# Attention of layer 1 as one loop over the head pairs of two batches, with 64-column fillers between its steps

### Which function is being tuned?

```python
# reference(), cut: D = 1024, 16 heads of 64, x of 16 x 2048 x 1024
xn = _layernorm(x, axis=-1)
x = x + _L1_attn_ref(xn, Wq, Wk, Wv, Wo, xsa_scale) + _L1_ffn_ref(xn, W1, b1, W2, b2)
...
def _L1_attn_ref(x, Wq, Wk, Wv, Wo, xsa_scale):
    q, k, v = (proj(Wq), proj(Wk), proj(Wv))        # x W^T, split into heads
    scores = jnp.einsum('bhqd,bhkd->bhqk', q, k) * SCALE
    attn = jax.nn.softmax(scores, axis=-1)
    out = jnp.einsum('bhqk,bhkd->bhqd', attn, v)
    dot = jnp.sum(out * v, axis=-1, keepdims=True)
    v_norm_sq = jnp.sum(v * v, axis=-1, keepdims=True) + EPS
    out = out - xsa_scale * (dot / v_norm_sq) * v
    return jnp.einsum('bsd,ed->bse', out, Wo)       # heads joined again
```

### Which lines change?

Phase 3 runs once. Its loop has 1024 steps: 16 units (8 head pairs of each of two batches) of four blocks of 512 queries and 16 blocks of keys. Keys and queries are projected per unit, one unit ahead, and values per four units (one half of the heads of one batch). These projections, the transposes of the scaled values, the dots and the output matmuls become filler groups of 8 pieces. Each piece is two matmuls on 64 columns of the array, into the two halves of one bank; groups alternate between two banks, and VectorE takes all of them out. A plan deals the groups to windows of 16 steps. Only the values of the first four units and keys and queries of the first unit are projected ahead of the loop, and 16 output groups stand behind it. Key and query weights are loaded per unit; values and sums are copied in one instruction; the probabilities have 6 buffers instead of 8.

The core of the diff (the lines taken out are those of the listing above):

```diff
@@ -226,9 +226,8 @@
     end_phase(K)
     phase2(K)
     end_phase(K)
-    for bi in (0, 1):
-        phase3(K, bi)
-        end_phase(K)
+    phase3(K)
+    end_phase(K)
     phase4(K)
 
 
@@ -1089,394 +1088,411 @@
 
...
+NP = 6
+NU = 16
+NS = NU * 64
+NXH = 4
+
+def p3_plan(K):
+
+    K.wins = []
+    for m in range(64):
+        K.wins.append([])
+    for u in range(NU):
+        b, p = divmod(u, 8)
+        g = [("U", u, 0), ("U", u, 1)]
+        if p in (2, 3, 6, 7) and u < 14:
+            half = (u + 2) // 4
+            g += [("V", half, 8 * (p % 2) + t) for t in range(8)]
+        if u < 15:
+            g += [(c, u + 1, k) for k in range(4) for c in "KQ"]
+        if u in (8, 9):
+            g += [("W", 0, 16 * (u - 8) + t) for t in range(16)]
+        sizes = {2: (2, 0, 0, 0), 10: (3, 3, 3, 1), 18: (5, 5, 6, 2), 26: (7, 7, 7, 5)}[len(g)]
+        for c in range(4):
+            K.wins[4 * u + c], g = g[:sizes[c]], g[sizes[c]:]
+    K.wins[62] = [("W", 1, t) for t in range(8)]
+    K.wins[63] = [("W", 1, t) for t in range(8, 16)]
+    K.pro = [("V", 0, t) for t in range(16)] + [(c, 0, k) for k in range(4) for c in "KQ"]
+    K.F = {}
+    for g in K.pro:
+        K.F[g] = len(K.F)
+    for m in range(64):
+        if m >= 1:
+            K.F[("D", m - 1, 0)] = len(K.F)
+        for g in K.wins[m]:
+            K.F[g] = len(K.F)
+    K.F[("D", 63, 0)] = len(K.F)
+    K.tail = [("W", 1, t) for t in range(16, 32)]
+    for g in K.tail:
+        K.F[g] = len(K.F)
+
+def p3_pieces(K, i):
+
+    if i < 5:
+        return []
+    m, r = divmod(i - 5, 16)
+    if m > 63:
+        return []
+    if r == 0:
+        return [(("D", m - 1, 0), 0)] if m >= 1 else []
+    g = K.wins[m]
+    n = 8 * len(g)
+    span = 8 if m % 4 == 3 and len(g) <= 2 else 15
+    lo, hi = n * min(r - 1, span) // span, n * min(r, span) // span
+    return [(g[k // 8], k % 8) for k in range(lo, hi)]
...
+        K.xk = [sb(f"xk{i}_", [P, 4 * D], BF16) for i in range(6)]
+        K.wk = [sb(f"wk{i}_", [P, D], BF16) for i in (0, 1)]
+        K.wq = [sb(f"wq{i}_", [P, D], BF16) for i in (0, 1)]
+        K.wvT = sb("wvT", [P, 4 * D], BF16)
+        K.kT = [sb(f"kT{i}_", [P, 2048], BF16) for i in (0, 1)]
+        K.qT = [sb(f"qT{i}_", [P, 2048], BF16) for i in (0, 1)]
+        K.vk = sb("vk", [P, 6 * 2048], BF16)
+        K.uT = [sb(f"uT{i}_", [P, 2048], BF16) for i in (0, 1)]
+        K.at = sb("at", [P, 10 * 2048], BF16)
+        K.Pr = [sb(f"Pr{i}_", [P, D], BF16) for i in range(NP)]
+        K.utok = sb("utok", [P, 2048], BF16)
+        K.OD = sb("OD", [P, D], F32)
+        K.vsq = sb("vsq", [P, 512], F32)
...
+def p3_pe(K):
     pe, S, t = K.pe, K.S, K.nc.tensor
...
+    pe.wait_ge(S.nx_ld, 16)
+    t.matmul(bank(K, 5)[:, 0:1], K.ones[0:1, :], K.xsr[:], start=True,
              stop=True).then_inc(S.p_nx, 1)
...
+    pe.wait_ge(S.v_nx, 1)
+    for g in K.pro:
+        for j in range(8):
+            p3_pe_piece(K, g, j)
+    for i in range(NS + 6):
+        if i < NS:
+            u, qc, kt = i // 64, i // 16 % 4, i % 16
+            if i % 64 == 0:
+                pe.wait_ge(S.v_fe, K.F[("Q", u, 3)] + 1)
+            if i >= 2:
+                pe.wait_ge(S.a_ex, i - 1)
             b0 = 2 * (i % 2)
             for par in (0, 1):
                 rows = slice(par * 64, par * 64 + 64)
...
+                mm = t.matmul(bank(K, b0 + par), K.kT[u % 2][rows, kt * P:(kt + 1) * P],
+                              K.qT[u % 2][rows, qc * 512:(qc + 1) * 512], start=True, stop=True)
             mm.then_inc(S.p_qk, 1)
...
+        if LAG <= i < NS + LAG:
+            p3_pe_av(K, i - LAG)
+        for g, j in p3_pieces(K, i):
+            p3_pe_piece(K, g, j)
+    p3_pe_piece(K, ("D", 63, 0), 0)
+    for g in K.tail:
+        for j in range(8):
+            p3_pe_piece(K, g, j)
...
+def p3_pe_av(K, i):
     pe, S, t = K.pe, K.S, K.nc.tensor
...
+    u, kt = i // 64, i % 16
+    if kt == 0:
+        pe.wait_ge(S.v_od, i // 16)
+        pe.wait_ge(S.v_fe, K.F[("V", u // 4, 15)] + 1)
+    pe.wait_ge(S.a_ex, i + 1)
+    pr = K.Pr[i % NP]
+    for par in (0, 1):
+        t.matmul(bank(K, 4)[par * 64:par * 64 + 64, :], p3_vk(K, u, kt, par),
+                 pr[:, par * 512:(par + 1) * 512],
+                 start=kt == 0, stop=kt == 15, skip_group_check=True)
+    for par in (0, 1):
+        mm = t.matmul(bank(K, 5)[par * 64:par * 64 + 64, :], K.onesb[:],
+                      pr[:, par * 512:(par + 1) * 512],
+                      start=kt == 0, stop=kt == 15, skip_group_check=True)
+    mm.then_inc(S.p_av, 1)
...
+def p3_pe_piece(K, g, j):
+
+    pe, S, t = K.pe, K.S, K.nc.tensor
+    kind, u, n = g
+    f = K.F[g]
+    bk = 6 + f % 2
+    if j == 0:
+        pe.wait_ge(S.v_fe, f - 1)
+    o = bank(K, bk)
+    last = j == 7
+    for par in (0, 1):
+        hs = slice(par * 64, par * 64 + 64)
+        if kind in "KQ":
+            xb = p3_xk(K, u // 8, 4 * n)
+            pe.wait_ge((S.wk_ld if kind == "K" else S.wq_ld)[u % 2], 16 * (u // 2 + 1))
+            w = (K.wk if kind == "K" else K.wq)[u % 2]
+            mm = t.matmul(o[hs].rearrange("p (a b) -> p a b", a=4),
+                          w[:, j * P + par * 64:j * P + par * 64 + 64], xb[:, :, j, :],
+                          start=j == 0, stop=j == 7, skip_group_check=True)
+        elif kind == "V":
+            xb = p3_xk(K, u // 2, n)
+            pe.wait_ge(S.wv_ld, 16 * (u + 1))
+            wv = K.wvT.ap().rearrange("p (i j r) -> p i j r", i=4, j=8)
+            mm = t.matmul(o[hs].rearrange("p (a b) -> p a b", a=4),
+                          xb[:, n % 4, j, hs], wv[:, :, j, :],
+                          start=j == 0, stop=j == 7, skip_group_check=True)
+        elif kind == "U":
+            pe.wait_ge(S.v_ut, 2 * u + n + 1)
+            c = (8 * n + j) * P
+            mm = t.transpose(t16(K, bk, BF16)[hs, j * P:(j + 1) * P],
+                             K.utok[:, c + par * 64:c + par * 64 + 64], K.ident[:])
+        elif kind == "W":
+            tt, hf = n // 2, n % 2
+            pe.wait_ge(S.wo1_ld, 16)
+            pe.wait_ge(S.v_at, 32 if u == 0 else 61 + n // 8)
+            w = K.woT.ap().rearrange("p (i j r) -> p i j r", i=8, j=8)
+            c = ((8 * u + j) % 10) * 2048 + tt * P + par * 64
+            mm = t.matmul(o[hs].rearrange("p (a b) -> p a b", a=4),
+                          K.at[:, c:c + 64], w[:, 4 * hf:4 * hf + 4, j, :],
+                          start=j == 0, stop=j == 7, skip_group_check=True)
+        else:
+            pe.wait_ge(S.v_pr, u + 1)
+            last = True
+            mm = t.matmul(o[hs], K.blk[:, hs], K.prod[:], start=True, stop=True,
+                          skip_group_check=True)
+    if last:
+        mm.then_inc(S.p_f, 1)
...
+def p3_se(K):
+    se, S, a = K.se, K.S, K.nc.scalar
+    p3_se_norm(K, 0)
+    for i in range(NS):
+        se.wait_ge(S.p_qk, i + 1)
+        if i >= NP:
+            se.wait_ge(S.p_av, i - NP + 1)
+        a.activation(K.Pr[i % NP][:], bank(K, 2 * (i % 2), 2), AF.Exp,
+                     bias=-14.0, scale=0.125).then_inc(S.a_ex, 1)
+        if i % 256 == 64 * 3 + 46 and i < 768:
+            p3_se_norm(K, i // 256 + 1)
...
+def p3_ve(K):
+    ve, S, v = K.ve, K.S, K.nc.vector
+    v.memset(K.xeps[:], XSA_EPS)
+    ve.wait_ge(S.p_nx, 1)
+    v.tensor_scalar_mul(K.nxs[:], bank(K, 5)[:, 0:1], -1.0)
+    v.drain().then_inc(S.v_nx, 1)
+    for g in K.pro:
+        p3_ve_take(K, g)
+        if g == ("V", 0, 15):
+            for hf in (0, 1):
+                p3_ve_utok(K, 0, hf)
+    for i in range(NS + 6):
+        if i % 16 == 1 and 17 <= i < NS + 2:
+            p3_ve_end(K, (i - 17) // 16)
+        for g, j in p3_pieces(K, i):
+            if j == 7 or g[0] == "D":
+                p3_ve_take(K, g)
+        if i % 64 in (58, 61) and i // 64 < 15:
+            p3_ve_utok(K, i // 64 + 1, (i % 64 - 58) // 3)
+    p3_ve_take(K, ("D", 63, 0))
+    for g in K.tail:
+        p3_ve_take(K, g)
...
+def p3_ve_end(K, m):
+
+    ve, S, v = K.ve, K.S, K.nc.vector
+    u, qc = divmod(m, 4)
+    ve.wait_ge(S.p_av, 16 * (m + 1))
+    v.drain()
+    v.tensor_copy(K.OD[:], bank(K, 4, 2)).then_inc(S.v_od, 1)
+    v.drain()
+    v.tensor_tensor(K.prod[:], K.OD[:, 0:512], K.uT[u % 2][:, qc * 512:(qc + 1) * 512],
+                    ALU.mult).then_inc(S.v_pr, 1)
...
+def p3_ve_take(K, g):
+
+    ve, S, v = K.ve, K.S, K.nc.vector
+    kind, u, n = g
+    f = K.F[g]
+    ps = bank(K, 6 + f % 2)
+    ve.wait_ge(S.p_f, f + 1)
+    if kind in "KQ":
+        ve.wait_ge(S.p_qk, 64 * (u - 1))
+        dst = (K.kT if kind == "K" else K.qT)[u % 2]
+        v.tensor_copy(dst[:, n * 512:(n + 1) * 512], ps).then_inc(S.v_fe, 1)
+    elif kind == "V":
+        ve.wait_ge(S.p_av, 64 * (4 * u - 2))
+        s0 = 4 * u % 6
+        vk = K.vk.ap().rearrange("p (s k) -> p s k", s=6)[:, :, n * P:(n + 1) * P]
+        src = ps.rearrange("p (s k) -> p s k", s=4)
+        k = min(4, 6 - s0)
+        if k < 4:
```

(259 more changed lines are left out.)

84 lines of the change are left out of this document (22 added, 62 removed).

### What did one profiled run look like?

The page is one execution under the profiler, slowest core; times in us unless marked ns, Lnnn a source line. Parts: engine busy times, 40 slices in busy tenths (PEclk is TensorE's granted clock), DMA queues, the critical chain, the costliest instruction groups (busy, mean ns, idle before and its releaser), DMA issues.

```text
span 4777.7 us, 69487 instructions; the slowest of 8 cores (4738.1 to 4777.7 us)
## 1 busy us (share of the span) xinstructions
PE 4201.1 (88%) x25856; PEld 1984.1 (42%) x25856; DVE 2326.0 (49%) x3228; ACT 2132.2 (45%) x2683; POOL 232.9 (5%) x425
## 2 busy tenths in 40 slices
...
GB/s 160 140 151 150 134 150 108 233 130 115 125 118 150 111 91 125 126 69 84 23 10 36 23 29 108 67 14 10 36 27 27 117 56 45 45 45 45 45 45 36
DMA packets 161555, 401.09 MB, mean 84 GB/s; under 512 B 20295, under 2 KB 36807, under 8 KB 160713
## 3 DMA queue, kind: packets, MB, share of 16 engines
...
## 4 chain that ended last, share of the span: by engine, by line
PE 74%; DMA 9%; DVE 6%; DVEq 4%; issue 3%; another core or an unknown queue 1%; ACT 1%; POOL 0%; ACTq 0%; SPq 0%; POOLq 0%
PE ps L1540 9%; PE ps L909 9%; PE ps L1570 9%; PE ps L1236 7%; PE ps L455 7%; PE ps L1223 7%; PE ps L1240 5%; DMA wnb<-L_ffn_W 3%; PE ps L867 3%; PE ps L1195 3%; PE ps L1299 3%; PE ps L1184 2%; PE ps L902 2%; PE ps L1266 2%; DMA s_w1t<-ternb 1%
## 5 line engine op out<-in xcount | busy, mean ns | idle before, releaser
L1327 ACT ACTIVATE Pr<-ps,shc 128x1024 bf16<-128x1024 f32 x1024 | 1109.5, 1117 | 160.8 <-PE ps L1223 112.2
L867 PE MATMUL ps<-xnB,w1f 128*128 128x512 bf16 x2048 | 499.5, 404 | 61.5 <-ACT hT L945 53.6
L945 ACT ACTIVATE hT<-ps,b1c 128x512 bf16<-128x512 f32 x256 | 173.2, 683 | 716.1 <-PE ps L867 715.7
L1236 PE MATMUL ps<-Pr,vk 128*64 128x512 bf16 x2048 | 419.1, 405 | 64.4 <-DVEq L1407 64.4
L1540 PE MATMUL ps<-u,q 128*128 128x512 fp8e4 x2048 | 466.3, 381 | 10.4 <-DVE z L1609 5.5
L1586 ACT ACTIVATE h<-z 128x512 bf16<-128x512 f32 x256 | 161.2, 630 | 701.7 <-DVE z L1609 701.6
L909 PE MATMUL ps<-w2f,hT 128*128 128x512 fp8e4 x2048 | 447.2, 379 | 0.0
L1570 PE MATMUL ps<-u,q 128*128 128x512 fp8e4 x2048 | 447.2, 379 | 0.0
L1223 PE MATMUL ps<-qT,kT 64*128 64x512 bf16 x2048 | 402.3, 388 | 11.5 <-ACT Pr L1327 2.5
L1240 PE MATMUL ps<-Pr,onesb 128*64 128x512 bf16 x2048 | 396.4, 382 | 0.0
L867 PEld LDWEIGHTS ps<-xnB,w1f 128*128 128x128 fp8e4 x2048 | 207.1, 103 | 324.7 <-issue 123.9
...
## 6 DMA issues: line engine op xcount, KB each, us to landing
wna<-L_ffn_W POOLq DMA_DIRECT2D x128, 512.0 KB, 4.1
wnb<-L_ffn_W POOLq DMA_DIRECT2D x128, 512.0 KB, 5.1
...
```

What stands on the lines that cost most here:

```text
L867: mm = t.matmul(o, K.w1f[:, ft * D + j * P:ft * D + (j + 1) * P], xb[:, :, j, :], start=j == 0, stop=j == 7)
L1236: t.matmul(bank(K, 4)[par * 64:par * 64 + 64, :], K.vk[:, hc:hc + 64], pr[:, par * 512:(par + 1) * 512], start=kt == 0, stop=kt == 15, ski ...
L1327: a.activation(K.Pr[i % NP][:], bank(K, 2 * (i % 2), 2), AF.Exp, bias=K.shc[:], scale=0.125).then_inc(S.a_ex, 1)
```

### What were the times without the change?

| | us |
|---|---|
| time, median of 3 (range) | 5026.84 (4763.83 to 5134.32) |
| the profiled execution's own time | 4778.83 |
| its span on the profiled core, the slowest | 4777.7 |
| spans of the 8 cores | 4738.1 to 4777.7 |
| TensorE busy | 4201.1 (88%) |
| VectorE busy | 2326.0 (49%) |
| ScalarE busy | 2132.2 (45%) |
| chain that ended last | PE 74%, DMA 9%, DVE 6%, DVEq 4% |

### What did the forecast say?

TensorE was taken to set the pace of the attention loops. Prologue 75, loop 1405 and tail 32 us sum to 1512, 150 less than the old 1660, so 4630 us from the profiled 4779; range 4540 to 4900 us.

### Faster or slower?

The changed kernel took 4620.52 us (median of 5 runs, 4603.01 to 4950.29), the kernel before 4771.34 us (median of 5, 4763.83 to 5134.32). The profiled execution after took 4620.52 us, and the span of its slowest core is 4619.2 us, 158.5 less than before.

What follows compares the result with a forecast made beforehand.

Steps and rivals of the forecast that it cites:

- filler pairs of 0.225 us: Attention loop: each filler pair moved into a step was to add 0.225 us, about the time of one matmul.
- A step's price: Attention loop, TensorE: a step with n filler pairs of 64 columns was to take about 0.88 + 0.225n us.
- The loop was put too long: New joined attention loop of 1024 steps, with fillers, dots, transposes and stalls: forecast at 1405 us.
- 389 for the filler pairs: New loop: 1728 filler pairs at 0.225 us each, 389 us in all.
- 25 for the transposes: New loop: 256 transpose pairs, taken as shorter than filler pairs, 25 us in all.
- 64 for the stalls: New loop: 64 stalls of about 1.0 us for the copy of the sums, 64 us in all.
- 10 us for an exponential: New loop: about 10 us where few fillers leave ScalarE in front.
- the exponential's whole 1.12 us: Attention loop, ScalarE: the exponential needs 1.12 us a step, so TensorE stays the limit nearly everywhere.
- The tail was put too short: Behind the new loop: a tail of 16 output groups, forecast at 32 us.
- the sum, 1512 us: New attention stage: prologue of 75 us, loop of 1405 and tail of 32, 1512 us together, 150 less than before.
- the 1660 us: Old attention stage: twice 165 us of projections, 614 of steps, 32 stalls of 1.0 and some 20 of tail.
- The strongest way to a slower kernel: Loop fillers: halves run one after the other, 0.21 us more for each of 2048 pairs, about 5060 us; slower: chance 0.09.

### Why was the prediction right?

**The main cause.** 4620.5 us were measured where 4630 were forecast. The gain has two parts of about equal size. Joining the two loops, with fillers still on all 128 columns and with the change's smaller parts (one copy, the constant bias, other buffers), brought the kernel to 4688 and 4698 us, about 80 less than the 4773 before; putting the fillers on 64 columns took another 78, to 4603 to 4620. The 64 columns alone, in the two loops of before, gave one run of 4701 us, some 72 less. Taken one by one, the parts come to about the gain of both.

**Where the time of the merge comes from.** The forecast took most of the projections ahead of the loops off and put their matmuls into the loop, as filler pairs of 0.225 us. The stages ahead of the two loops were 310 us; 70 us are left. The loops grew from 1266 to 1348 us and the tails lost 6: 164 us less in all. With full-width fillers the loop took 1440 us, and more than two thirds of the 240 us were gone again.

The moved work itself is hardly cheaper in the loop: 122 more groups of 8 pairs at 0.215 us and the transposes come to some 224 us there, against 240 saved ahead. Most of the gain lies in what the loops of before lost. By an estimate from step times and waits, 752 steps with a filler fell from 1.195 to 1.09 us (79 us); 272 without one were held by ScalarE at 1.005 us, where TensorE needs 0.875, and fillers now stand in most steps (35 us); the stalls for the copy of values and sums fell by 15 us; and 17 us are gone in which fillers waited for a load of activations, a term that the forecast did not have:

```profile
L1266 PE MATMUL ps<-xk,wqT 128*128 128x512 bf16 x384 | 150.7, 392 | 17.2 <-DMA xk<-s_xn 17.2
```

224 less these terms is 78 us, and the loops grew by 82. Of the terms only the tile shape (some 72 us in the two loops of before) and the constant bias (18 us of the 35) were run by themselves. The granted clock of the loops, 0.99 and 0.98 before and 1.00 after, is a further small part that no run separates.

**A step's price.** The forecast read from the steps of before that a change of the array's tile shape costs 0.1 us, and priced a step at 0.88 us and a filler pair at 0.225. The new timeline shows 0.875 and 0.215, with 0.22 us from the ones pair to a 64-column filler, and 0.31 to a full-width one in the merged kernel. The Trainium skill, in "TensorEngine Tiling (Array Packing)", Key Properties, says that a change of tiling mode drains the engine while tiles of one mode run in parallel. The traces agree in what either costs: about 0.1 us for a change, and 0.215 us for both halves of a pair.

**The loop was put too long, 1405 us against 1347.** By the measured prices the terms are 1024 steps x 0.875 = 896, 1728 filler pairs x 0.215 = 372, dots 14, transposes about 14 (an estimate) and stalls for the copy 49: 1345 us. The forecast took 389 for the filler pairs, 25 for the transposes, 64 for the stalls, as before, though one copy of 1.2 us had replaced two, and 10 us for an exponential that would set the pace of steps with few fillers. It also held the exponential's whole 1.12 us against a step. In the loops of before, steps without a filler were 1.005 us apart, since successive exponentials overlap; with the constant bias they are 0.92 us apart. So the term that was most mis-sized is the filler pairs' 389 us, followed by the stalls and the transposes.

**The tail was put too short, 32 us against 78.** Its 32 us are 2.0 us for each of 16 output groups, about what their matmuls take. The last dot came 11 us after the last score pair, and then each group took about 3.9 us: in the queue that stores and loads output tiles, each load waited for the store issued just ahead of it, and the next store waited behind the load. With the load issued one group later, the stretch from the last score pair to the next phase fell from 104 to 80 us, and the tail to the last addition from 76 to 52. This error and that of the loop cancel in part; that the sum, 1512 us against 1496, looks better than its terms is luck. So it is with the 1660 us at which the forecast put the stretch of before, and which is what was measured: per batch it took 165 us ahead of the loop where 154 and 156 were measured, 646 for the loop (632 and 634), and 20 for the tail (42 and 42).

**The strongest way to a slower kernel did not come about.** It had the two halves of a filler run one after the other, 0.21 us more a pair and about 5060 us in all; a pair costs 0.215 us.

**What could have been mistaken for the cause.** The change also made the exponential's bias a constant, and the instruction fell from 1117 to 1026 ns. Over 1024 exponentials that would be 93 us. But a constant bias in the kernel before was worth 0.4%, about 18 us, and a column of memory put back into the changed kernel left it at 4617 us: TensorE sets the pace, and ScalarE only waits longer for scores with the constant, 318 us instead of 259.
